# Cross attention of a decoder layer: energies one unit further ahead, and the order of the steps on PE, DVE and POOL changed

## The diff under test

In the cross attention PE makes the energies of unit w+1 in its step w, at the step's end, where it made those of unit w at the beginning; `shift_log` moves to the front of the step. DVE does sum, `out_tile` and then the maximum of the next unit, where the order was `out_tile`, maximum, sum. POOL does the low part of the logarithm between the two remainder halves of the unit before, where it came ahead of both. No instruction is added or left out.

```diff
@@ POOL
-            for w in range(UNITS + 1):
-                if w < UNITS:
-                    pool.wait_ge(x_log, 2 * w + 2)
-                    if w >= 2:
-                        pool.wait_ge(x_shift2, w - 1)
-                    pool.tensor_tensor(xlog_lo[:, w % 2, :], xlog[:, w % 2, :], xlog_hi[:, w % 2, :],
-                                       ALU.subtract).then_inc(x_lo, 1)
-                if w == 0:
-                    continue
-                a, hi, lo, cols = weights_of(w - 1)
-                pool.wait_ge(x_exp2, w)
-                for heads in (slice(0, 8), slice(8, 16)):
-                    pool.tensor_tensor(lo[:, heads, cols], a[:, heads, cols], hi[:, heads, cols],
-                                       ALU.subtract).then_inc(x_low, 1)
+            def low_half(w, half):
+                if not 0 <= w < UNITS:
+                    return
+                a, hi, lo, cols = weights_of(w)
+                heads = slice(8 * half, 8 * half + 8)
+                pool.wait_ge(x_exp2, w + 1)
+                pool.tensor_tensor(lo[:, heads, cols], a[:, heads, cols], hi[:, heads, cols],
+                                   ALU.subtract).then_inc(x_low, 1)
+
+            def split_log(w):
+                if not 0 <= w < UNITS:
+                    return
+                pool.wait_ge(x_log, 2 * w + 2)
+                if w >= 2:
+                    pool.wait_ge(x_shift2, w - 1)
+                pool.tensor_tensor(xlog_lo[:, w % 2, :], xlog[:, w % 2, :], xlog_hi[:, w % 2, :],
+                                   ALU.subtract).then_inc(x_lo, 1)
+
+            for w in range(UNITS + 2):
+                low_half(w - 2, 0)
+                split_log(w - 1)
+                low_half(w - 2, 1)
@@ DVE
+            max_heads(0)
             for w in range(UNITS + 3):
-                n, since = w - UL - 6, w - 2 * UL - 4
-                if n >= 0 and n % 2 == 0:
-                    out_tile(n // 2)
+                n, since = w - UL - 5, w - 2 * UL - 4
                 if since >= 0:
...
-                max_heads(w)
                 sum_heads(w - 1)
+                if n >= 0 and n % 2 == 0:
+                    out_tile(n // 2)
+                max_heads(w + 1)
@@ PE
+            energies(0)
             for w in range(UNITS + 4):
-                energies(w)
+                shift_log(w - 2)
                 weighted(w, 0)
-                shift_log(w - 2)
                 weighted(w, 1)
+                energies(w + 1)
                 since = w - 2 * UL - 4
...
                 shift_max(w)
```

## What the kernel has to compute

```python
x = x + attn(layernorm(x), ...)
x = x + xattn(layernorm(x), ctx, ctx, ...)
x = x + ffn(layernorm(x), ...)

def xattn(query, key, value, ...):          # 16 heads of 8
    ...
    energy = jnp.einsum('bhqd,bhkd->bhqk', Qh, Kh) * scale
    attn = jax.nn.softmax(energy, axis=1)    # over the heads
    out = jnp.einsum('bhqk,bhkd->bhqd', attn, Vh)
    return out.transpose(0, 2, 1, 3).reshape(b, -1, 128) @ Wo_w.T + Wo_b
```

## Baseline

| | before |
|---|---|
| time, median of 3 | 688.64 us (688.16 to 690.85) |
| profiled execution: own time, span | 689.91 us, 688.0 us |
| mean granted TensorE clock | 0.922 |
| busy: PE, DVE, ACT, POOL | 598.7 (87%), 458.4 (67%), 363.5 (53%), 347.0 (50%) us |
| the same in 500 to 520 us of the span | 16.40, 13.06, 12.87, 11.97 of 20 us |

### Profiler output for the unedited kernel

The page is one execution under the profiler, slowest core; times in us unless marked ns, Lnnn a source line. Parts: engine busy times, 40 slices in busy tenths (PEclk is TensorE's granted clock), DMA queues, the critical chain, the costliest instruction groups (busy, mean ns, idle before and its releaser), DMA issues.

```text
span 688.0 us, 17234 instructions
## 1 busy us (share of the span) xinstructions
PE 598.7 (87%) x7252; PEld 339.7 (49%) x7252; DVE 458.4 (67%) x723; ACT 363.5 (53%) x560; POOL 347.0 (50%) x267
## 2 busy tenths in 40 slices
PE   6769999999999999999999999777778898854795
PEld 2414666655666556665666553233445555521231
DVE  1857787877878778787787244777666676474432
ACT  3525665556655566555665414367658576524540
POOL 3206767666676666767667800047565655600000
PEclk9859999999999999999999999879999999855598
DMA  8023323233232332323324000000000000000001
GB/s 292 1 60 80 81 61 94 62 79 78 64 94 60 81 77 65 94 58 83 72 70 94 1 1 0 1 4 2 2 2 1 3 2 1 2 0 1 0 15 46
DMA packets 32878, 32.42 MB, mean 47 GB/s; under 512 B 5313, under 2 KB 30754, under 8 KB 32802
## 3 DMA queue, kind: packets, MB, share of 16 engines
q1 hardware_dynamic: 32802, 31.33, 18.2%
HBM read 5.04 MB, written 1.05 MB: 9 GB/s over the span
## 4 chain that ended last, share of the span: by engine, by line
PE 57%; DVE 15%; POOL 13%; issue 10%; ACT 3%; DMA 1%; POOLq 0%; SPq 0%; DVEq 0%; ACTq 0%
PE ps L1012 54%; POOL r L390 7%; DVE m_q L761 6%; POOL xn_lo L390 4%; PE ps L1156 2%; POOL xlog_lo L383 2%; DVE parts L717 2%; DVE xe L717 1%; DMA xT<-in_x 1%; DVE r L970 1%; DVE r L801 1%; POOL r L359 1%; PE ps L1112 1%; ACT r L644 0%; DVE r L796 0%
## 5 line engine op out<-in xcount | busy, mean ns | idle before, releaser
L359 POOL TENSOR_TENSOR r<-r 128x1024 f16<-128x1024 f32 x128 | 239.7, 1894 | 132.2 <-ACT r L479 132.2
L761 DVE TENSOR_REDUCE m_q<-ps 128x2 f32<-128x1024 f32 x128 | 156.2, 1221 | 60.4 <-PE ps L1012 60.3
L1012 PE MATMUL ps<-r 96*128 96x64 f16 (+3 forms) x1536 | 159.2, 263 | 9.5 <-ACT r L571 4.8
L479 ACT ACTIVATE r<-ps 128x1024 f32<-128x1024 f32 x128 | 126.3, 1011 | 67.5 <-PE ps L1012 67.5
L1012 PEld LDWEIGHTS ps<-r 96*128 96x128 f16 (+3 forms) x1536 | 71.9, 102 | 79.3 <-ACT r L571 12.8
L1012 PE MATMUL ps<-v_hi,r 128*128 128x65 f16 x2048 | 103.9, 194 | 0.4 <-POOL r L359 0.4
L1012 PEld LDWEIGHTS ps<-v_hi,r 128*128 128x128 bf16 (+1 forms) x2048 | 97.9, 97 | 7.9 <-issue 6.8
L1012 PE MATMUL ps<-v_lo,r 128*128 128x64 f16 x1024 | 99.7, 192 | 0.0
L1012 PEld LDWEIGHTS ps<-v_lo,r 128*128 128x128 bf16 x1024 | 93.5, 98 | 0.2
L831 DVE TENSOR_REDUCE xm<-ps 128x64 bf16<-128x1024 f32 x40 | 49.0, 1224 | 46.3 <-PE ps L1012 45.9
L383 POOL TENSOR_TENSOR xlog_lo<-xlog,xlog_hi 128x64 f16<-128x64 f32 x40 | 12.2, 305 | 110.9 <-ACT xlog L561 110.9
(11 more groups left out here) (189 smaller groups left out, 1012.8 us busy)
## 6 DMA issues: line engine op xcount, KB each, us to landing
r<-parts SPq DMA_DIRECT2D x96, 128.0 KB, 2.5
r<-xe SPq DMA_DIRECT2D x96, 128.0 KB, 2.4
xT<-in_x SPq DMA_DIRECT2D x4, 256.0 KB, 4.4
r<-m_row SPq DMA_DIRECT2D x64, 1.0 KB
out_T<-xT SPq DMA_DIRECT2D x4, 256.0 KB
r<-in_wq SPq DMA_DIRECT2D x1, 512.0 KB, 6.3
r<-in_wk SPq DMA_DIRECT2D x1, 512.0 KB, 7.1
r<-in_wv SPq DMA_DIRECT2D x1, 512.0 KB, 8.0
```

The lines of the kernel that those rows point to most:

```text
L359: pool.tensor_tensor(prob_lo[:, h, tiles, :], prob[:, h, tiles, :], prob_hi[:, h, tiles, :], ALU.subtract).then_inc(lo_pool, 1)
L479: act.activation(prob[:, h, 2 * half:2 * half + 2, :], st[half], ACT.Exp, scale=DH ** -0.5).then_inc(exp_done[half], 1)
L761: dve.tensor_reduce(m_q[:, slot, :, q], ps[:, 5:7, :], AX_X, ALU.max).then_inc(max_done, 1)
L1012: return pe.matmul(o, lhsT, rhs, start=start, stop=stop, skip_group_check=True)
```

## A guess before measuring

No engine is full in the cross attention; a loop across PE, ACT and POOL sets the rate. Early units +4, main units without pieces -2, those with pieces +1 to +2: together +3, 691.6 us, range 684 to 697.

## Measured

New time over old: 1.0142, so slower.

The changed kernel takes 699.38 us (median of 4 runs, 698.79 to 701.11) against 689.61 us for the kernel before on the same chips: a ratio of 1.0142, 95% interval 1.0116 to 1.0168. It is slower by 9.8 us. The profiled execution has a time of 698.79 us and a span of 696.9 us, 8.9 us over the span before.

The account below looks back on a forecast made before the run.

Parts of the forecast that it names:

- slower as the likeliest side: Whole kernel: slower by over 0.5% had chance 0.45, within 0.5% 0.33, faster by over 0.5% 0.22.
- The loop: Cross attention, PE-ACT-POOL: a 1.02 us remainder half enters between exponential and split in every unit, making 3.5 us per unit.
- the hand-overs: Cross-attention loop: passing work between engines adds some 0.1 us to the summed durations.
- Some 10 early units: Start of the cross attention: each loses 0.4 us from the longer loop, +4 us together.
- The main units without pieces: Cross attention, 8 main units without extra pieces: each gains about 0.25 us, -2 us together.
- The units with pieces: Cross attention, 22 main units with extra pieces: 4.0 us against 3.9 or so, +1 to +2 us together.
- a piece would be nearly wholly on PE's loop: Cross attention, five steps of eight: PE's loop is about 3.3 us, so about 1 us of extra piece lengthens it.
- The way to the other side: Cross attention: 30 main units gain 0.3 us each against 4 us early loss, 683.5 us; faster by over 0.5%: 0.22.

## Afterwards

### Why the prediction was right or wrong

The main cause of the 9.8 us is the order in which steps stand on one loop of PE, ACT and POOL. It costs at two places. POOL's first remainder half now stands between the exponential and the log split in every unit (3.61 us per unit, 3.1 in the early units before): units 0 to 10 lost 4.9 us. And PE's energies for the next unit now wait inside their own step for the exponential that frees their slot, with the extra pieces of the projection, the norm and the scores behind that wait, so that wait and piece add up: units 20 to 39 lost 5.9 us. With the pieces moved ahead of the energies, and nothing else, units 20 to 39 took 70.0 us in place of 81.5 (75.6 in the kernel before), and the kernel fell from 699.4 to 685.2 us, under the 689.6 us of the kernel before. With POOL's old order put back alone units 0 to 10 took 34.0 us in place of 36.9, and the kernel 688.8 us. With POOL's new order alone in the old kernel it took 690.1 us. So POOL's new order by itself, and the new order of PE and DVE by itself, cost nothing that can be measured; both together cost 9.8 us.

The forecast was 691.6 us, range 684 to 697, with slower as the likeliest side. The side was right, the size far too small. Point by point:

- The loop: a remainder half comes onto the path between exponential and split, and a unit takes 3.5 us. Right, measured 3.61. The sum of durations was right, the hand-overs were put at 0.1 us and measured 0.08 from ACT to POOL and 0.15 from POOL to PE.
- Some 10 early units lose 4 us together. Measured +4.9 us (36.9 against 32.0), the extra being in the main those hand-overs.
- The main units without pieces win 2 us. Measured -2.0 us for units 10 to 20. This is partly luck: 0.9 us of it is a short stretch at half clock that only the kernel before had there. At full clock its units were 3.73 us apart on average, 0.12 us over the new ones, where the forecast had a gain of 0.25 us each.
- The units with pieces lose 1 to 2 us, since they come to 4.0 us against 3.9 or so. This step failed. Units 20 to 39 lost 5.9 us (81.5 against 75.6 us). The new price was right on average where the clock stayed full: units 28 to 36 took 31.9 us, 4.0 us each. The old price was too high: at full clock the pieces were nearly free in the old order, some 3.8 us per unit (an estimate from 30.3 us for eight). By this estimate about 3.5 us of the 5.9 are the order. The forecast had seen that a piece would be nearly wholly on PE's loop. It left out that ACT's work of the norm waits for the piece and delays the exponential in turn: the three longest units took 4.04, 4.59 and 4.85 us, and PE waited 0.93 and 1.19 us in them. With the pieces ahead they took 3.64, 3.80 and 3.84 us.
- The granted clock of PE was put at nothing; the forecast does not name it. It falls to 1.2 GHz for some 17 us, right behind PE's long waits; units 24 to 28 took 19.4 us, and 14.9 us at the same places of the next batch. With the unit ahead of them, which took 4.13 in place of 3.61 us, this is 5.1 us of loss. The kernel before lost some 2.8 us in units 20 to 39 to two stretches of about 3 us each, so some 2.4 us of the 5.9 are the clock. The long stretch came at the same unit in the changed kernel and in the two that had POOL's or DVE's old order put back, all with the pieces behind the energies; it did not come in the traced execution with the pieces ahead; and with the waits filled by repeated products it was some 3 us long. The Trainium skill, page "TensorE: Matmul & The Clock Gate", Part 1, says that the clock is gated by how busy PE has been of late. The trace agrees: the fall comes behind 8 us in which PE was busy for 3.07 and 2.47 of 4 us. Why it lasts 17 us here and 3 us in the kernel before, behind 2.48 of 4 us, was not tested.
- Behind the cross attention the forecast had no difference, and the span shows +3.5 us. Of this, 1.1 us is the longer way from the last log split to the last exponential (2.63 against 1.51 us). The other 2.3 us arise in the feed-forward part, whose instructions are the same; its clock stays at 0.53 at 656 to 661 us and is 0.66 at 666 to 671, where the kernel before had 1.00 at 655 to 665. The kernel with POOL's old order put back, whose PE has the same order, took 90.5 us from its last exponential to its end, the kernel before 90.4 and the changed one 92.7, so it is not PE's order alone. What it is was not tested.
- Against this stand 3.3 us that the changed kernel is ahead at the first log split. The first maximum starts at 442.3 us in place of 444.1, by instructions that are the same up to there. Of this, 1.3 us are there as early as 17 us of the span (one and the same ACT instruction starts at 16.38 in place of 17.64 us), and the cause stays open. The other 1.6 us come between the first maximum and the first split, mostly from the change on PE: with the energies of unit 1 made earlier, its maximum no longer stands between the first exponential and the sum of unit 0, which starts 1.06 us behind the start of that exponential in place of 2.24. This was not forecast.
- The way to the other side, old pieces already paid and new ones hidden in PE's wait, was put at 683.5 us and was half right: the pieces can be hidden in that wait and win (685.2 us), but only when they stand ahead of the energies. In the change they stand behind.
- That DVE does the sum ahead of the maximum, as the change is described, is no change of their order. Listed instruction by instruction, sum and maximum alternate as before; only nine instructions of the pieces move behind a maximum. With this part put back the kernel took 703.1 us, so it is no cause of the loss.

### What to carry to other kernels

When work is moved one unit ahead, look up which wait it then has inside its own step: with three slots, the energies of unit w+1 need what unit w-2 frees in that very step. Put independent work in front of such a wait, never behind it; here that order alone was worth 14 us, the clock included. Price a loop as durations plus hand-overs, and add to it, unit by unit, what occasional work puts on each engine of the loop, not only on the one that shows it. And two edits that each come out even can cost together, so time them apart and together. When stretches of two traces are compared, look at the granted clock of both first: here three short falls in the kernel before made it look slower than its order was.

### What the runs showed of the hardware

- PE's granted clock fell to half though in the 8 us before it no single wait of PE was longer than 1.19 us; PE had been busy for 3.07 and 2.47 of 4 us. It stayed at half for some 17 us although PE was then busy for 3.67 to 4.00 of every 4 us. With 32 more products in each of three steps of eight it was at half for about 3 us. In the kernel before, PE had been busy for 2.48 of 4 us and the clock was then at half for about 3 us.
- Instructions that are the same, at the same place in the program, took 36.9 and 39.7 us for units 0 to 10 in two kernels, with granted clocks of 0.91 and 0.72 at their start (440 to 460 us). An early wait at another clock can thus look like the effect of an edit that is not yet reached.
